# The last unit's silu through tanh in place of a third table load, with new instruction orders and PSUM banks

**Profile.** The page is one execution under the profiler, slowest core; times in us unless marked ns, Lnnn a source line. Parts: engine busy times, 40 slices in busy tenths (PEclk is TensorE's granted clock), DMA queues, the critical chain, the costliest instruction groups (busy, mean ns, idle before and its releaser), DMA issues.

```text
span 69.6 us, 1409 instructions; the slowest of 8 cores (69.1 to 69.6 us)
## 1 busy us (share of the span) xinstructions
PE 62.6 (90%) x387; PEld 39.9 (57%) x387; DVE 57.3 (82%) x233; ACT 52.3 (75%) x127; POOL 39.2 (56%) x84
## 2 busy tenths in 40 slices
PE   0999987999999899999998999989999998899960
PEld 0989673544768688655352426347322377789850
DVE  0167999999999999999899698677988898989940
ACT  2458658865668998999999998899999597547300
POOL 5712889887765939833494902737920653484200
PEclk9999999999999999999999999999999999999999
DMA  0877100000000000000000000000000000010111
GB/s 0 218 123 212 29 10 0 0 0 5 0 14 5 0 0 0 0 0 0 0 0 0 5 0 0 9 0 0 0 0 0 0 0 9 0 38 0 36 39 38
DMA packets 2535, 1.38 MB, mean 20 GB/s; under 512 B 352, under 2 KB 2528, under 8 KB 2528
## 3 DMA queue, kind: packets, MB, share of 16 engines
q1 hardware_dynamic: 2384, 1.23, 6.8%
q10 hardware_dynamic: 144, 0.07, 0.5%
HBM read 1.03 MB, written 0.26 MB: 19 GB/s over the span
## 4 chain that ended last, share of the span: by engine, by line
PE 48%; DVE 21%; issue 10%; POOL 8%; ACT 5%; DMA 4%; DVEq 0%; POOLq 0%
PE psum L984 14%; PE psum L972 7%; PE psum L880 5%; PE psum L889 5%; PE psum L926 4%; DMA wraw<-in_L_ffn_w_gate 4%; POOL wa L336 4%; DVE psum L578 3%; PE psum L866 2%; PE psum L898 2%; PE psum L872 2%; POOL rstd L349 2%; POOL xq L342 2%; DVE qp L740 1%; PE psum L946 1%
## 5 line engine op out<-in xcount | busy, mean ns | idle before, releaser
L538 ACT ACTIVATE probs<-psum 128x1024 f32<-128x1024 f32 x20 | 19.2, 1026 | 0.3 <-PE psum L972 0.2
L827 PE MATMUL psum<-ident 128*128 128x128 f32 x52 | 10.6, 332 | 1.9 <-POOL ident L322 1.9
L984 PE MATMUL psum<-probs,v_sb 128*32 128x512 f32 x80 | 10.4, 603 | 0.2 <-issue 0.2
L827 PEld LDWEIGHTS psum<-ident 128*128 128x128 f32 x52 | 9.1, 242 | 2.5 <-POOL ident L322 1.9
L407 POOL TENSOR_SCALAR_AFFINE_SELECT probs<-probs 128x1024 f32<-128x1024 f32 x6 | 6.6, 1127 | 4.7 <-DVE kp L745 2.1
L336 POOL TENSOR_TENSOR ha<-h,hinv 128x352 f32<-128x352 f32 (+1 forms) x8 | 5.5, 691 | 3.6 <-DVE hinv L588 3.4
L880 PE MATMUL psum<-wT,xT 128*128 128x352 f32 (+2 forms) x20 | 7.0, 430 | 0.3
L349 POOL TENSOR_TENSOR rstd<-vareps,half 128x1 f32<-128x1 f32 x8 | 4.3, 550 | 4.7 <-ACT square L485 4.7
L889 PE MATMUL psum<-wT,xT 128*128 128x352 f32 (+2 forms) x20 | 6.7, 415 | 0.0
L972 PE MATMUL psum<-qT,kT 32*128 32x512 f32 x40 | 6.2, 493 | 0.1
L342 POOL TENSOR_TENSOR hq<-ht,hscale 128x352 f32<-128x352 f32 (+1 forms) x6 | 4.3, 722 | 3.1 <-DVE ht L604 3.1
(11 more groups left out here) (132 smaller groups left out, 159.0 us busy)
## 6 DMA issues: line engine op xcount, KB each, us to landing
out<-x_out SPq DMA_DIRECT2D x4, 64.0 KB, 1.6
wraw<-in_L_ffn_w_gate SPq DMA_DIRECT2D x1, 192.0 KB, 2.8
wraw<-in_L_ffn_w_up SPq DMA_DIRECT2D x1, 192.0 KB, 4.7
x<-x_in SPq DMA_DIRECT2D x3, 64.0 KB, 4.0
wraw<-in_L_ffn_w_down SPq DMA_DIRECT2D x1, 176.0 KB, 3.9
wqkv_sb<-in_L_attn_w_qkv SPq DMA_DIRECT2D x1, 96.0 KB, 3.7
x<-x_in ACTq DMA_DIRECT2D x1, 64.0 KB, 2.3
wo_sb<-in_L_attn_w_o SPq DMA_DIRECT2D x4, 16.0 KB
```

What stands on the lines that cost most here:

```text
L538: act.activation(probs[:, at:at + PAIR * J * P], psum[:, first:first + PAIR * 512], ACT.Exp, scale=ATT_SCALE).then_inc(s_exp.of(n), 1)
L827: pe.matmul(bank(place, P), ident[:, :], ident[:, :], start=True, stop=True)
L984: ins = pe.matmul(bank(PV_BANK[t])[g * ROWS:(g + 1) * ROWS, :], cols(v_sb, kt * G + g, ROWS), group_probs(m, g), start=m == FIRST_STEP[t], ...
```

**Old kernel.**

| what | value |
|---|---|
| time, median of 3 runs | 71.34 us (71.32 to 71.48) |
| the profiled execution | 71.39 us |
| span of its slowest core | 69.6 us (cores 69.1 to 69.6) |
| granted TensorE clock | full in all slices |
| busy: PE / DVE / ACT / POOL | 62.6 / 57.3 / 52.3 / 39.2 us |
| busy in 20 to 26 us: PE / DVE / ACT | 5.56 / 5.81 / 5.06 of 6 us |
| busy in 32 to 38 us: PE / DVE / ACT | 5.69 / 5.41 / 5.96 of 6 us |
| busy in 50 to 56 us: PE / DVE / ACT | 6.00 / 5.14 / 4.98 of 6 us |
| busy in 56 to 62 us: PE / DVE / ACT | 5.32 / 5.46 / 4.08 of 6 us |
| busy in 62 to 68 us: PE / DVE / ACT | 5.33 / 4.81 / 2.29 of 6 us |

**Computes.**

```python
def fp4_quant_dequant(x):            # blocks of 16 along the last dim
    scale = max(max(abs(block)) / 6.0, 1e-12)
    idx = searchsorted(_MID, abs(block / scale))
    return _GRID[idx] * sign(block) * scale      # grid 0, .5, 1, 1.5, 2, 3, 4, 6
def ffn(x, w_gate, w_up, w_down):    # 128 -> 352 -> 128, all operands quantised
    h = silu(fp4_linear(x, w_gate)) * fp4_linear(x, w_up)
    return fp4_linear(h, w_down)
def attn(x, w_qkv, w_o):             # 16 heads of 8, 4 key/value groups, L2-normed q and k, rope, causal
    ...
x = x + 0.5 * ffn(layernorm(x))
x = x + attn(layernorm(x))
x = x + 0.5 * ffn(layernorm(x))      # x is 8 x 512 x 128, one sequence per core
```

**Change tried.** Unit 7's three pieces take Tanh on ScalarE (`gate_tanh`) and `gated` on VectorE, as units 4 to 6 do; the load of the second Silu table goes. The load of the Exp table moves ahead, to right behind the first pass's last silu and ahead of the copy of the third transposed weight. Several pieces of work change their engine: the copies out of PSUM of the first x0 tile, of the first k and of x's unit 6 go to VectorE, those of the second q, the second x1, the third output and the last h piece to ScalarE, the third v (from ScalarE) to VectorE; the scaling back of x of unit 4 and of h piece 2 goes to VectorE, that of h piece 1 to GpSimd; the divisions of h's pieces 4 and 9 go to GpSimd and that of piece 5 to VectorE, and the division of the fourth attention output moves from GpSimd to VectorE. All PSUM bank numbers are new, and so are the orders of all five lists, and the places and numbers of the TensorE products that only fill (`keep_clock`). The diff, cut to the signals, ScalarE's whole list, and the second pass on VectorE and TensorE:

```diff
-        s_xdeq = Signal("x_quantised", "GGGGGGGV")
+        s_xdeq = Signal("x_quantised", "GGGGVGGV")
         s_hmax = Signal("h_max", "V" * 10)
         s_hscale = Signal("h_scale", "V" * 10)
         s_hinv = Signal("h_inverse", "V" * 10)
-        s_hdiv = Signal("h_divided", "GGGGVGGGGV")
+        s_hdiv = Signal("h_divided", "GGGGGVGGGG")
         s_hmag = Signal("h_magnified", "A" * 10)
...
-        s_silu = Signal("silu_ready", "AAAAVVVAAA")
-        s_th = Signal("tanh_ready", "----AAA")
+        s_silu = Signal("silu_ready", "AAAAVVVVVV")
+        s_th = Signal("tanh_ready", "----AAAAAA")
         s_hid = Signal("h_ready", "V" * 10)
         s_hT = Signal("h_transposed", "P" * 10)
-        s_hTe = Signal("h_evacuated", "AAAAAAAVVV")
+        s_hTe = Signal("h_evacuated", "AAAAAAAVVA")
         s_down = Signal("down_ready", "P" * 10)
-        s_x1T = Signal("x1_ready", "AVAA")
-        s_xout = Signal("out_ready", "AAVV")
+        s_x1T = Signal("x1_ready", "AAAA")
+        s_xout = Signal("out_ready", "AAAV")
...
-        s_v = Signal("v_ready", "VVAV")
+        s_v = Signal("v_ready", "VVVV")
...
-            load_weights(); evac_x0(0); load_table(0, ACT.Silu); square_x(0); magnify(qw, 0); evac_x0(1)
-            magnify(qx, 0); magnify(qw, 1); evac_x0(2); evac_x0(3); square_x(1); square_x(2); evac_w(0); evac_x(0)
-            magnify(qx, 1); magnify(qx, 2); evac_w(1); square_x(3); silu(0); magnify(qx, 3); evac_x(1); evac_wqkv()
-            magnify(qw, 2); silu(1); evac_x(2); magnify(qh, 0); silu(2); evac_x(3); silu(3); wo_mean(); evac_w(2)
-            evac_h(0); magnify(qh, 1); evac_x1(0); centre_wo(); magnify(qh, 2); evac_qk(0); square_qk(0)
-            magnify(qh, 3); evac_h(1); square_a(0); load_table(1, ACT.Exp); evac_h(2); evac_qk(1); square_qk(1)
-            square_a(1); evac_x1(2); evac_h(3); high_q(0); high_k(0); square_a(2); square_qk(2); evac_x1(3)
-            evac_qk(2); evac_q(0); evac_k(0); evac_qk(3); high_k(1); high_q(1); evac_v(2); square_a(3); square_qk(3)
-            exp(0); exp(1); exp(2); exp(3); exp(4); exp(5); exp(6); exp(7); exp(8); exp(9); exp(10); exp(11)
-            square_x(4); square_x(5); evac_q(3); magnify(qx, 4); magnify(qx, 5); exp(12); exp(13); exp(14)
-            gate_tanh(4); exp(15); square_x(6); gate_tanh(5); magnify(qx, 6); exp(16); exp(17); exp(18); exp(19)
-            magnify(qh, 4); evac_x(6); magnify(qh, 5); gate_tanh(6); load_table(2, ACT.Silu); square_x(7); evac_h(4)
-            magnify(qx, 7); evac_out(0); magnify(qh, 6); evac_x(7); silu(7); silu(8); silu(9); evac_h(5)
-            magnify(qh, 7); evac_h(6); magnify(qh, 8); magnify(qh, 9); evac_out(1)
+            load_weights(); load_table(0, ACT.Silu); square_x(0); magnify(qx, 0); magnify(qw, 0); evac_x0(1)
+            evac_x0(2); magnify(qw, 1); evac_x0(3); square_x(1); square_x(2); evac_x(0); evac_w(0); magnify(qx, 1)
+            magnify(qx, 2); evac_w(1); square_x(3); silu(0); evac_x(1); magnify(qx, 3); magnify(qw, 2); evac_wqkv()
+            silu(1); evac_x(2); evac_x(3); magnify(qh, 0); silu(2); silu(3); load_table(1, ACT.Exp); evac_w(2)
+            evac_h(0); magnify(qh, 1); evac_x1(0); magnify(qh, 2); wo_mean(); square_qk(0); evac_qk(0); centre_wo()
+            magnify(qh, 3); evac_h(1); square_a(0); evac_x1(1); evac_h(2); evac_qk(1); square_qk(1); evac_h(3)
+            square_a(1); evac_x1(2); high_q(0); high_k(0); evac_x1(3); square_a(2); square_qk(2); evac_q(0)
+            evac_qk(2); square_a(3); high_q(1); evac_qk(3); high_k(1); exp(0); evac_q(1); exp(1); square_qk(3)
+            exp(2); exp(3); exp(4); exp(5); exp(6); exp(7); exp(8); exp(9); exp(10); exp(11); square_x(4)
+            square_x(5); evac_q(3); magnify(qx, 4); magnify(qx, 5); exp(12); exp(13); exp(14); gate_tanh(4); exp(15)
+            gate_tanh(5); exp(16); exp(17); square_x(6); magnify(qh, 4); magnify(qx, 6); exp(18); exp(19)
+            magnify(qh, 5); gate_tanh(6); square_x(7); evac_h(4); magnify(qx, 7); evac_out(0); magnify(qh, 6)
+            evac_x(7); gate_tanh(7); gate_tanh(8); gate_tanh(9); evac_h(5); evac_h(6); magnify(qh, 7)
+            magnify(qh, 8); magnify(qh, 9); evac_out(1); evac_out(2); evac_h(9)
 
...
-            block_max(qh, 4, s_xcode.done(6)); block_max(qh, 5, s_exp.done(17)); block_scale(qh, 4)
-            block_inverse(qh, 4); divide_blocks(qh, 4); block_scale(qh, 5); block_inverse(qh, 5); round_sum(qh, 4)
-            code(qh, 4); turn_pv(3); denominators(3); gated(6); turn_o(3); hidden(6); block_max(qx, 7)
-            block_max(qh, 6); block_scale(qx, 7); block_scale(qh, 6); block_inverse(qx, 7); block_inverse(qh, 6)
-            divide_blocks(qx, 7); round_sum(qh, 5); round_sum(qx, 7); code(qx, 7); dequantise(qx, 7); code(qh, 5)
-            round_sum(qh, 6); code(qh, 6); hidden(7); block_max(qh, 7); hidden(8); block_scale(qh, 7)
-            block_max(qh, 8); block_inverse(qh, 7); block_scale(qh, 8); hidden(9); block_inverse(qh, 8)
-            block_max(qh, 9); block_scale(qh, 9); block_inverse(qh, 9); round_sum(qh, 7); divide_blocks(qh, 9)
-            dequantise(qh, 9); evac_out(2); evac_h(7); evac_h(8); evac_h(9); evac_out(3)
...
+            denominators(2); divide_o(2); evac_x(5); turn_o(2); gated(4); hidden(4)
+            block_max(qh, 4, s_exp.done(15)); gated(5); block_scale(qh, 4); block_inverse(qh, 4)
+            block_max(qx, 6, s_exp.done(16)); hidden(5); block_scale(qx, 6); block_inverse(qx, 6)
+            divide_blocks(qx, 6); block_max(qh, 5, s_xdiv.done(6)); round_sum(qx, 6); block_scale(qh, 5)
+            code(qx, 6); block_inverse(qh, 5); round_sum(qh, 4); divide_blocks(qh, 5); code(qh, 4); evac_x(6)
+            round_sum(qh, 5); turn_pv(3); denominators(3); divide_o(3); turn_o(3); gated(6); block_max(qx, 7)
+            hidden(6); block_scale(qx, 7); block_max(qh, 6); block_inverse(qx, 7); block_scale(qh, 6)
+            divide_blocks(qx, 7); block_inverse(qh, 6); round_sum(qx, 7); code(qx, 7); dequantise(qx, 7)
+            code(qh, 5); round_sum(qh, 6); code(qh, 6); gated(7); gated(8); hidden(7); hidden(8); block_max(qh, 7)
+            gated(9); block_scale(qh, 7); block_max(qh, 8); block_inverse(qh, 7); hidden(9); block_scale(qh, 8)
+            block_max(qh, 9); block_inverse(qh, 8); block_scale(qh, 9); block_inverse(qh, 9); round_sum(qh, 7)
             code(qh, 7); round_sum(qh, 8); round_sum(qh, 9); code(qh, 8); code(qh, 9); dequantise(qh, 8)
-            dequantise(qh, 9); evac_out(2); evac_h(7); evac_h(8); evac_h(9); evac_out(3)
+            dequantise(qh, 9); evac_h(7); evac_h(8); evac_out(3)
...
-            up(6, s_hcode.done(4)); centre_x1(3); keep_clock(2, 0); centre_attended(3); transpose_h(4)
-            residual(4, s_hid.done(6)); attended(0); keep_clock(1, 0); down(4); keep_clock(2, 0); transpose_x(7)
-            keep_clock(1, 0); gate(7); up(7); gate(8); up(8); gate(9, s_hcode.done(6)); up(9); transpose_h(5)
-            transpose_h(6, s_hid.done(8)); residual(5, s_silu.done(9)); attended(1); down(5); residual(6)
-            attended(2); down(6); transpose_h(7); transpose_h(8); transpose_h(9); residual(7); attended(3); down(7)
-            down(8); down(9)
...
+            transpose_h(4); residual(4, s_th.done(6), s_silu.done(6)); attended(0); keep_clock(1, 7); down(4)
+            keep_clock(3, 2); transpose_x(7); keep_clock(1, 0); gate(7); gate(8); up(7); up(8)
+            gate(9, s_hcode.done(6)); up(9); transpose_h(5, s_th.done(8), s_silu.done(8)); transpose_h(6)
+            residual(5); attended(1); down(5); residual(6, s_hid.done(9)); attended(2); down(6); transpose_h(7)
+            transpose_h(8); transpose_h(9); residual(7); attended(3); down(7); down(8); down(9)
```

More of the change, by code:

```diff
@@ L52, in macaron_block @@
     RING = 8
[L55 to L72, removed]
+    W_BANK = (2, 3, 0)
+    WBIG_BANK = (2, 3, 6)
+    CW_BANK = (2,)
+    X0_BANK = (4, 0, 1, 5)
+    XC_BANK = (1, 6, 4, 1, 6, 7, 3, 6)
+    XBIG_BANK = (4, 5, 0, 7, 4, 2, 0, 1)
+    X_BANK = (3, 5, 0, 1, 4, 5, 6, 7)
+    G_BANK = (2, 1, 2, 1, 4, 6, 4, 0, 7, 5)
+    U_BANK = (4, 5, 6, 4, 7, 7, 0, 1, 4, 6)
+    HBIG_BANK = (4, 3, 1, 2, 2, 3, 5, 1, 4, 5)
+    H_BANK = (6, 3, 3, 2, 2, 7, 2, 1, 5, 4)
+    D_BANK = (7, 7, 4, 0, 4, 3, 6, 7)
+    P_BANK = (6, 1, 4, 0)
+    NORM_BANK = (5, 3, 1, 1)
+    K_BANK = (7, 7, 1, 0)
+    Q_BANK = (2, 5, 3, 3)
+    SCORE_BANK = (6, 2, 4, 6, 4, 6, 4, 2, 6, 4, 2, 0, 0, 6, 0, 2, 0, 4, 6, 4)
+    PV_BANK = (2, 0, 5, 1)
     with ExitStack() as ctx:
@@ L174, in macaron_block @@
         s_hcode = Signal("h_coded", "V" * 10)
-        s_hdeq = Signal("h_quantised", "GVGVGGGGVV")
+        s_hdeq = Signal("h_quantised", "GGVVGGGGVV")
         s_wT = Signal("w_transposed", "PPP")
@@ L182, in macaron_block @@
         s_x0T = Signal("x0_transposed", "PPPP")
-        s_x0Te = Signal("x0_evacuated", "AAAA")
+        s_x0Te = Signal("x0_evacuated", "VAAA")
         s_xc = Signal("x_centred", "P" * 8)
@@ L227, in macaron_block @@
```

(94 more changed lines are left out.)

40 lines of the change are left out of this document (3 added, 37 removed).

**Forecast.** It took VectorE and TensorE in turn, not ScalarE, to bound the second pass. From 71.34 us, 0.25 us off for earlier attention and 0.0 for the tail gave about 71.1 us, range 70.4 to 71.8 us.

**After the run.** Run time went up by 1.7%.

The kernel after took 72.65 us (median of 4 runs, 72.53 to 72.68) against 71.34 us before: ratio 1.0172, with a 95% interval of 1.0155 to 1.0188. The prediction named 71.1 us and a range up to 71.8 us. The span of the slowest core grew from 69.6 to 71.0 us (all eight cores between 70.8 and 71.0) and the granted clock stayed full, so the loss is in the program.

A forecast was written before the change was run, and what follows sets the result against it.

The forecast's parts named there:

- Attention starts 0.5 us earlier, of which half counts: Entry into attention: one q copy off VectorE starts attention some 0.5 us earlier; half counted, 0.25 us off the time.
- The removed Silu load ends nothing sooner: Second pass, ScalarE: almost none of the load's 1.28 us lies on the path, as ScalarE idled 0.20 us behind it.
- Three `gated` cost 0.8 us on VectorE, and the same is taken off again, so the tail is level: Unit 7 to the end: some 0.8 us added, about 0.8 us moved to GpSimd and ScalarE; level within 0.3 us.
- The Exp load holds up the weight copy, and the first down projection by 0.5 us: First pass, ScalarE: strongest way to a slower kernel, the 0.5 us not given back; slower in all had chance 0.29.
- The bound of 71.7 us: Whole kernel: the time if the Exp load's 0.5 us delay of the first down projection is not given back.

**Why the prediction was wrong.**

**The main cause.** The kernel got slower chiefly because the new orders and engines bring the third and all later exponentials late (the third at 33.64 instead of 32.88 us), not because of tanh. With the change's lists up to the twelfth exponential, and the old ones with Silu behind them, the kernel took 72.32 us against 71.35 us, 0.97 us of the whole change's 1.3 us. Counted the other way, the new lists behind the twelfth exponential alone, tanh included, took 71.93 us, which leaves 0.7 us to the first half. And Silu put back in the kernel after returned only 0.2 us (72.44 us). Two parts of the first half were measured by themselves in the old kernel. The change's first pass alone cost 0.37 us (71.84 against 71.47 us). In its trace the scaling of h piece 1 went to GpSimd, behind two divisions, so its transposition began at 22.40 instead of 21.91 us, and the first exponential at 31.26 instead of 30.95 us. The moves at the entry alone cost 0.62 us (72.09 against 71.47 us): two PSUM copies (k of tile 0, v of tile 2) went into VectorE's queue, and the q copy of tile 1 (0.60 us) between the first two exponentials on ScalarE. From 32 to 50 us of the kernel before, TensorE is busy for 17.4 us and ScalarE for 17.3 us of 18, so nothing is won back. In the kernel after the lateness of the third exponential stands on two chains that end together. ScalarE has that q copy and the squares of q and k of tile 3 among its first three exponentials, where it had neither. And TensorE turns k of tile 1 only at 32.19 us (30.79 us before), behind the second pair of scores.

**"Attention starts 0.5 us earlier, of which half counts": wrong in sign, and the step that failed.** It counted one copy of q taken off VectorE (0.69 us there) and not where it went. The copy of q took its place on ScalarE between two exponentials, which had run back to back, and two other copies came the other way. The first exponential started as before (30.90 and 30.95 us), but the third 0.76 us later; before, twelve had run without a gap. I had seen that ScalarE is full there, and used it only to halve the gain, not to price an instruction put into the full stretch. These moves alone cost 0.62 us where the sum has a gain of 0.25 us. The scaling of h piece 1 on GpSimd has no term in the sum at all; the new first pass that holds it cost 0.37 us.

**"The removed Silu load ends nothing sooner": right.** The kernel before with tanh and without the load had its square of unit 7 at 57.97 us, against 57.99 us with it; ScalarE waited 1.71 us instead. The tanh ahead of the load ended at 56.29 us, the load ran from 56.30 us, and the next instruction started at 57.59 us, so the whole switch took 1.3 us, and the prediction's 1.28 us was the right price. The Trainium skill, page "ScalarE: Activation LUTs", section "What ACT_TABLE_LOAD costs", states about 1283 ns for the load and some 1380 ns of draining beside it, about 2.66 us a switch. The load of 1.28 us agrees; the rest doesn't show here.

**"Three `gated` cost 0.8 us on VectorE, and the same is taken off again, so the tail is level": first half right, second wrong.** Tanh alone in the old kernel cost 0.92 us at the last copy, close to the 0.8 us. The new tail with its moves gave back only 0.53 us of it, so the tail is 0.41 us longer where the prediction allowed 0.3 us either way: from the first gate product of unit 7 to the last copy it takes 6.22 us before, 7.16 us with tanh alone (61.12 to 68.28 us), and 6.63 us after. The two copies taken off VectorE gave nothing: from the start of its last scaling back to its last output copy it is 1.98 us before and after (65.38 to 67.36, 66.66 to 68.64 us). The 0.53 us all come ahead of that, where the division of piece 9 left VectorE and the order is new; how they share it wasn't measured.

**"The Exp load holds up the weight copy, and the first down product by 0.5 us": the mechanism named for a slower kernel, and not the one that came.** The gate product of unit 3 had been moved ahead, the last silu ended in time, the copy started at 18.73 us (18.79 us before), and the first down product at 19.68 us (19.73 us before). With the new first pass but the load, the w_o work and the x1 copy back in their places the kernel took 72.16 us, with all of these moved 71.84 us: together they helped by 0.32 us, and the trace puts that on the x1 copy, for which the projection of tile 1 waited when VectorE made it. The bound of 71.7 us, and the range's 71.8 us, were short because the largest piece, the entry into attention, was entered with the wrong sign.

**What stays open.** A repair of the entry in the new kernel (two banks changed, the q copy back on VectorE, the orders of TensorE and VectorE with it) didn't make it faster, 73.09 us, as VectorE then held up the same scores. So no run took the loss at the entry away in the new kernel, and that its late third exponential is made by the moves which cost 0.62 us in the old one is argued from the traces, not shown. TensorE's new order there, the place of tile 3's squares and the banks were never changed alone. Nor was it measured how the 0.37 and 0.62 us add up: the twelfth exponential ends at 43.05 us in the kernel after and at 43.06 us with the entry's moves alone. The halves measured apart sum to 0.2 us more than the whole at the last copy, so they aren't fully independent.

**What to carry to other kernels.**

Where two engines run a stretch without a gap, count an instruction moved into it in full (here a 0.60 us copy put between the first two exponentials, and the twelfth ended 0.67 us later), and one taken off a neighbour as nothing unless that neighbour's wait ended last: price a move on the engine that receives it. Ask of a removed table load only what its engine waited for next; here that was VectorE, and 1.28 us bought nothing while the `gated` instructions that replaced it cost 0.92 us in the old order. When a change carries a new order for everything, split it at points where the lists agree and time the halves: the named part was the smaller one here.

**What the runs showed of the hardware.**

A switch of ScalarE's table between two functions took 1.3 us from the end of the one to the start of the next (56.29 to 57.59 us), with no further pause. Scaling an h piece of 352 columns took 0.79 us on GpSimd and 0.52 to 0.66 us on VectorE. Of the 0.49 us by which h piece 1 was ready later, 0.12 us are that difference (0.78 against 0.66 us), 0.14 us came from its code, which VectorE had later, and the other 0.23 us its place behind two divisions. The cores of one execution don't run in step: in the kernel before, the first silu began between 11.83 and 12.36 us from core to core, so a difference between the slowest cores of two traces holds such a shift too.
